# Router of a mixture of experts: the eight experts chosen from the logits, exponentials and weights computed behind the mask

### What does this kernel compute?

```python
router_logits = x @ w_gate                       # T = 1024 tokens, E = 64 experts
probs = jax.nn.softmax(router_logits, axis=-1)
topk_w, topk_idx = jax.lax.top_k(probs, K)       # K = 8
topk_w = topk_w / jnp.sum(topk_w, axis=-1, keepdims=True)
combine = jnp.zeros((T, E)).at[jnp.arange(T)[:, None], topk_idx].add(topk_w)
h = jnp.einsum('th,ehd->etd', x, w13)
gate, up = (h[..., :I], h[..., I:])
y = jnp.einsum('eti,eih->eth', silu(gate) * up, w2)
out = jnp.einsum('eth,te->th', y, combine)
```

### What does the change do?

The 8 largest of each token are taken from the logits in PSUM, and the mask is made from them directly. The subtraction comes behind the mask and subtracts the largest of the 8; the row sum, its reciprocal and the product with it are gone. The sum over the eight chosen exponentials is taken from the masked weights, behind the list of places.

```diff
-            def wide(col):
-                return col.unsqueeze(2).broadcast_to([P, HALF, E])
+            LOW = -3.0e38
+            top_of = slot8.rearrange("p (t k) -> p t k", t=NT)
 
             for g, c in enumerate(tiles):
                 v.wait_ge(s["logits"], g + 1)
-                st.link(v.tensor_reduce(t8[1][:, c], logits[g], AX, ALU.max))
-                v.tensor_tensor(probs[:, c, :], logits[g], wide(t8[1][:, c]), ALU.subtract).then_inc(s["logit_shift"], 1)
-            for g, c in enumerate(tiles):
-                v.wait_ge(s["logit_exp"], g + 1)
-                st.link(v.tensor_reduce(t8[2][:, c], probs[:, c, :], AX, ALU.add))
-                st.link(v.reciprocal(t8[2][:, c], t8[2][:, c]))
-                st.link(v.tensor_tensor(probs[:, c, :], probs[:, c, :], wide(t8[2][:, c]), ALU.mult))
-
-                top = [st.add(v.max(out=slot8[:, K * t:K * t + K], in_=probs[:, t, :])) for t in range(NT)[c]]
+                top = [st.add(v.max(out=slot8[:, K * t:K * t + K], in_=logits[g][:, t % HALF, :])) for t in range(NT)[c]]
                 for t, done in zip(range(NT)[c], top):
                     st.wait(done)
-                    st.add(v.match_replace(rest[:, t, :], slot8[:, K * t:K * t + K], probs[:, t, :], -1.0))
+                    st.add(v.match_replace(rest[:, t, :], slot8[:, K * t:K * t + K], logits[g][:, t % HALF, :], LOW))
                 st.wait()
-                v.tensor_scalar(mask[:, c, :], rest[:, c, :], 0.0, None, ALU.is_lt).then_inc(s["mask"], 1)
-            st.link(v.tensor_reduce(t8[3], slot8.rearrange("p (t k) -> p t k", t=NT), AX, ALU.add))
-            st.link(v.reciprocal(t8[3], t8[3]))
+                v.tensor_scalar(mask[:, c, :], rest[:, c, :], 0.5 * LOW, None, ALU.is_lt).then_inc(s["mask"], 1)
+                v.tensor_tensor(probs[:, c, :], logits[g], top_of[:, c, 0:1].broadcast_to([P, HALF, E]), ALU.subtract).then_inc(s["logit_shift"], 1)
 
             v.wait_ge(s["counts"], 1)
...
             st.link(v.tensor_scalar(row16, neg_row, -1.0, None, ALU.mult))
 
+            v.wait_ge(s["logit_exp"], 2)
             st.link(v.tensor_tensor(wdense, probs, mask, ALU.mult))
+            st.link(v.tensor_reduce(t8[3], wdense, AX, ALU.add))
+            st.link(v.reciprocal(t8[3], t8[3]))
             v.tensor_tensor(wdense, wdense, t8[3].unsqueeze(2).broadcast_to([P, NT, E]), ALU.mult).then_inc(s["wdense"], 1)
```

### What did one profiled run look like?

One profiled execution on the slowest core, in us unless ns is written; L12 is line 12 of the kernel. 1 busy time (PEld: TensorE's weight loads), 2 busy tenths in 40 slices (PEclk: granted clock), 3 DMA queues, 4 the chain that ended last, 5 costly groups with the idle time before them and its releaser, 6 DMA issues.

```text
span 510.3 us, 8241 instructions
## 1 busy us (share of the span) xinstructions
PE 353.2 (69%) x1731; PEld 246.2 (48%) x1734; DVE 384.6 (75%) x1022; ACT 270.7 (53%) x641; POOL 257.8 (51%) x237
## 2 busy tenths in 40 slices
PE   5556587777777336559833199999999999997000
PEld 3223132322333113337722188888898899886000
DVE  3789798999999879889679755666665676667932
ACT  3759766664765158672309355666566555544000
POOL 6240889996997115330000577666622304564773
PEclk9878599998999865767755589999999999999555
DMA  8998999000000010000290279889876768788344
GB/s 234 314 326 289 383 388 387 4 1 1 0 1 0 1 42 0 1 0 1 78 314 21 66 217 279 264 273 277 258 224 191 243 208 268 241 266 258 94 128 119
DMA packets 62880, 84.98 MB, mean 167 GB/s; under 512 B 7578, under 2 KB 42098, under 8 KB 62834
## 3 DMA queue, kind: packets, MB, share of 16 engines
q1 hardware_dynamic: 56370, 65.57, 39.0%
q0 software_dynamic: 6464, 18.91, 13.4%
HBM read 48.67 MB, written 35.78 MB: 165 GB/s over the span
## 4 chain that ended last, share of the span: by engine, by line
PE 47%; DVE 22%; ACT 9%; issue 8%; DMA 6%; POOL 4%; POOLq 2%; SPq 1%; ACTq 0%; DVEq 0%
PE ps L1361 15%; PE ps L1379 10%; PE ps L1169 6%; DVE big L556 4%; PE ps L1342 3%; DMA g<-in_L_ffn_w_dram 3%; PE ps L1370 3%; POOLq L431 2%; DMA wgate<-in_L_ffn_w_gate_dram 2%; DVE big L568 2%; ACT area L1041 2%; POOL big L393 2%; DVE big L477 2%; PE ps L1157 2%; PE ps L1275 1%
## 5 line engine op out<-in xcount | busy, mean ns | idle before, releaser
L425 POOL DMA_INDIRECT area<-y_dram,g x64 | 61.3, 958 | 67.6 <-DVE g L789 39.3
L438 POOL DMA_INDIRECT w<-y_dram,g x64 | 60.5, 945 | 68.9 <-PE ps L1361 39.2
L393 POOL TENSOR_TENSOR big<-w,big 128x1024 f32<-128x1024 f32 x32 | 75.2, 2351 | 26.0 <-DVE big L522 21.3
L556 DVE TENSOR_TENSOR_SCAN big<-ps,big 128x1024 f32<-128x1024 f32 x32 | 72.9, 2279 | 4.1 <-ACT ps L937 2.8
L1169 PE MATMUL ps<-big,ident 128*128 128x512 f32 x128 | 65.4, 624 | 2.6 <-POOL big L380 1.8
L1379 PE MATMUL ps<-g,area 96*128 96x256 f32 x202 | 61.6, 386 | 1.6 <-DMA g<-in_L_ffn_w_dram 1.5
L1361 PE MATMUL ps<-w,big 128*128 x256 | 52.9, 330 | 0.0
L1361 PE MATMUL ps<-w,area 128*128 128x192 f32 x252 | 51.7, 327 | 0.4 <-ACT area L1062 0.3
L839 DVE SCALAR_TENSOR_TENSOR area<-ps,big,area 128x96 f32<-128x96 f32 x64 | 20.3, 318 | 38.3 <-ACT area L1068 34.3
L1068 ACT ACTIVATE area<-ps 128x96 f32<-128x96 f32 x127 | 31.7, 250 | 29.6 <-PE ps L1361 29.1
L1361 PEld LDWEIGHTS ps<-w,area 128*128 128x128 f32 x252 | 43.8, 189 | 5.0 <-ACT area L1062 1.9
(11 more groups left out here) (258 smaller groups left out, 753.4 us busy)
## 6 DMA issues: line engine op xcount, KB each, us to landing
y_dram<-w SPq DMA_DIRECT2D x2, 8192.0 KB, 34.7
y_dram<-area SPq DMA_DIRECT2D x64, 256.0 KB, 3.4
w<-in_L_ffn_w_dram SPq DMA_DIRECT2D x16, 768.0 KB, 9.5
g<-in_L_ffn_w_dram SPq DMA_DIRECT2D x101, 96.0 KB
ctxT<-in_L_ffn_w_dram SPq DMA_DIRECT2D x26, 96.0 KB
area<-in_L_ffn_w_dram SPq DMA_DIRECT2D x2, 1024.0 KB, 10.6
xt<-in_x_dram SPq DMA_DIRECT2D x1, 1024.0 KB, 5.9
y_dram<-area SPq DMA_DIRECT2D x1, 1024.0 KB, 5.5
```

Source lines behind the costliest of these rows:

```text
L393: pool.tensor_tensor(pair(lb[2 + m % 2]), bsb[m % 2].unsqueeze(1).broadcast_to([P, NH, 512]), du[:, :, 512 * c:512 * c + 512], ALU.mult).t ...
L425: pool.indirect_dma_start(g_buf[j % GATHERS], None, rows, bass.IndirectOffsetOnAxis(ap=idx[:, j:j + 1], axis=0)).then_inc(gathered[j % GAT ...
L438: pool.indirect_dma_start(picks[q], None, y_dram, bass.IndirectOffsetOnAxis(ap=slot[:, n:n + 1], axis=0)).then_inc(picked[t], 16)
L556: v.tensor_tensor_scan(lb[4 + m % 2], bank(2 * (m % 2), 2), lb[2 + m % 2], 0.0, ALU.mult, ALU.add).then_inc(s["scan"], 1)
```

### How fast was the old version?

| what | before |
|---|---|
| median of 3 runs | 510.4 us (509.14 to 510.41) |
| the profiled execution's own time | 512.02 us |
| its span in the trace | 510.3 us |
| TensorE (PE) busy, share of the span | 353.2 us, 69% |
| VectorE (DVE) busy | 384.6 us, 75% |
| ScalarE (ACT) busy | 270.7 us, 53% |
| GpSimd (POOL) busy | 257.8 us, 51% |
| chain that ended last, by engine | PE 47%, DVE 22%, ACT 9%, issue 8%, DMA 6% |
| mean granted TensorE clock | 0.838 of full speed |

### What was expected?

It took VectorE's serial chain from second logits to second mask, then what that mask releases, as the bound. The mask's 4.64 us passes on as 510.4 - 4.6 = 505.8 us, between 503.8 and 508.0 us.

### Faster or slower?

The edit saved 1.1% of the run time.

The changed kernel takes 506.35 us (median of 15 executions, 501.08 to 509.12) where the kernel before, beside it, takes 510.41 us (median of 15, 507.66 to 515.02). The medians stand 4.06 us apart. The ratio, which is taken over the executions and not from the two medians, is 0.9893, with a 95% interval of 0.9856 to 0.9930: about 1.1% faster, between 3.6 and 7.3 us of 510.4 us. Executions in a slower state are left out of the ratios: the one of 509.12 us here, with which the mean times would stand at 0.9898, and one of 1230.65 us of the kernel before beside the experiments.

What follows compares the result with a forecast made beforehand.

Steps and rivals of the forecast that it cites:

- Group 0's work fits into VectorE's wait for the second logits, and group 1 goes straight to its maxima, 4.64 us earlier.: On VectorE: group 0's some 2.1 us fits the 4.32 us wait; second mask starts at 257.91 us, not 262.55 us.
- Reading the logits from PSUM costs nothing.: At VectorE's maxima: a 128x256 reduction from PSUM takes the same 0.42 us as other VectorE work of that size.
- The late sum of the weights is hidden behind ScalarE's one-hots.: In VectorE's segment work: a 0.69 us reduction and 0.2 us reciprocal put its one-hots 0.9 us later, losing nothing.
- Everything behind moves by the same amount.: From the one-hots to the kernel's end: all moves earlier by 4.6 us, from 510.4 to 505.8 us.
- An added wait for the experts' second weights could eat the gain.: Experts' stage: one more load wait, one being 5.11 us, gives about 510.9 us; within 0.3% had chance 0.07, slower 0.04.

### Why was the prediction right, and what it left out?

The main cause is the shorter chain on VectorE between the second logits and the second mask: 6.05 us before, 1.45 us in the changed kernel. The 4.60 us that this leaves pass to the end of the kernel; the measured gain is 1.07% of 510.4 us, 5.5 us, with an interval of 3.6 to 7.3 us, and 4.1 us by the medians. That the median of 506.35 us stands 0.6 us from the predicted 505.8 us is closer than executions from 501.08 to 509.12 us can vouch for, and partly luck.

- *Group 0's work fits into VectorE's wait for the second logits, and group 1 goes straight to its maxima, 4.64 us earlier.* It held: 4.60 us. With group 0 made to wait for the second logits too, the mask came 3.43 us behind them, so 1.98 us come from the overlap and 2.62 us from operations that left the chain. The overlap needed the new operations: with the old ones merely reordered, VectorE waited 3.17 us for ScalarE's exponential and its 1.28 us table load, and the ratio was 1.0000.
- *Reading the logits from PSUM costs nothing.* Nearly: on the chain group 1's four maxima took 0.61 us from PSUM where they had taken 0.59 us from SBUF, and the four replacements 0.81 us where they had taken 0.79 us; these 0.04 us are the difference between 4.64 and 4.60 us. (The rows that the step named hold no 128x256 work from SBUF; the trace of the kernel before does, the row sum with 0.41 us.) The Trainium skill, "VectorE: DVE Perf Modes", section "The TRN2 errata", has a fixed part of 120 cycles for each instruction from PSUM against 58 from SBUF at 0.96 GHz, which, as an estimate from that page of the Trainium skill, would be 0.065 us for each instruction and 0.5 us for these eight; the rows show 0.04 us, and the measurement decides.
- *The late sum of the weights is hidden behind ScalarE's one-hots.* It held: the added reduction took 0.69 us and the last one-hot matmul's wait for ScalarE shrank from 2.39 to 1.43 us, but did not end. VectorE's segment work before was done at 281.87 us, not 281.3 us as the step read it, and still ahead of that matmul at 283.39 us.
- *Everything behind moves by the same amount.* With 4.55 us of unused work put between the second logits and group 1's maxima of the changed kernel, the ratio to the kernel before was 0.9995 (0.9958 to 1.0032), so the move passes on, to within some 2 us. But the step took the 256.50 us of the second logits, and all that lies behind, as fixed, and there it failed in the single execution: the traces show the second logits at 252.80 to 257.65 us, early where TensorE ran them at 2.4 GHz and late where at 1.2 GHz, and counts and ranks that took 2.45 us behind the mask before and 1.63 us in the changed kernel's trace, where the earlier mask found the clock still high (a mean of 0.92 from 253.0 to 256.5 us, against 0.50 behind the mask before). That 0.82 us was in no term of the sum. It is seen in that one trace; five others, of the kernel before and of variants, have 22.6 us from mask to first gather, also one in which the kernel before had run its logits at the high clock: its mask came 4.6 us later behind them, and the clock behind it was 0.51.
- *An added wait for the experts' second weights could eat the gain.* It did not: three such waits of over 4 us stood on the chain before, and three after. The chain of waits of the changed kernel:

```profile
389.79 4.55 DMA g<-in_L_ffn_w_dram
...
416.54 4.66 DMA g<-in_L_ffn_w_dram
...
448.67 5.18 DMA ctxT<-in_L_ffn_w_dram
```

They sum to 14.39 us; those of before were 4.50, 4.82 and 5.11 us, 14.43 us in all. In the other traces there were two or three, of up to 6.4 us, at other places, and the stretch from the first gather to the end varied from 224.4 to 228.1 us over the six traces. The clock goes with a difference too: the kernel before took 509.2 us on average in the 10 of 40 executions with a mean granted TensorE clock of 0.85 or more, and 512.5 us in the other 30. Executions of one kernel lie up to 8 us apart, how much of it by each of the two is not shown, and so a gain of 4.6 us had to be read from many executions and from the stage, not from two spans.

What stays open: whether the change makes the higher clock more frequent. The changed kernel had a mean clock of 0.85 or more in 6 of 15 executions, the kernel before, in runs made later, in 10 of 40; no run here separates that from chance. It is not what makes the gain: at mean clocks of 0.85 or more the changed kernel took 502.7 us on average and the kernel before, in those later runs, 509.2 us, 6.5 us more; below 0.85 it was 507.2 and 512.5 us, 5.3 us more. That the gain is larger at the high clock fits the 0.82 us of counts and ranks, but the runs were not made beside each other. The 0.9 us between the 4.6 us of the chain and the 5.5 us of the ratio lies within the interval, and no more is claimed for it.

### What carries over to other kernels?

Look for a result of another engine that a decision does not need: the order of the logits decides the experts, so the exponential, its table load and the normalization could go behind the mask, and only then did the idle time ahead of it become usable. Read the gain in the stage, from the arrival of the input to the release of the next engine, and check with a delay of the same size that it passes to the end. And place what was taken off the chain where another engine ends later anyway: here it cost 0.96 us of slack and no time.

### What did the runs show of the hardware?

The same TensorE instructions ran at 0.50 or 1.00 of full speed in different executions of one kernel: the sixteen matmuls of the second logits took 3.51 us or 2.02 us on the chain of the kernel before. The two rows, from two traces of that kernel, are:

```profile
252.96 3.51 PE ps L1291 x16
```

```profile
251.32 2.02 PE ps L1291 x16
```

The first logits and the second transposes ahead of them took 2.85 and 1.92 us in the one and 1.97 and 1.04 us in the other. Together this moved the arrival of the second logits from 256.50 to 253.35 us, by two thirds of what the whole change is worth.
